# Seven gathered tiles of the second layer collected by ScalarE, row by row

## What was changed

In each of seven rounds of three chunks, GpSimd leaves out the last tile of the third chunk. ScalarE loads that tile's 128 row numbers as one line, reads them into registers some at a time (`ROWS_AT` says how many in which group) and starts one transfer of one row for each, into `stage`. When all have landed and the place in `xsrc` is free, one transfer copies `stage` there; TensorE waits for it. The windows of four groups lie in two buffers, side by side in the narrow branch.

```diff
+AIDED = (CH - XB) // XB
+AID_AT = 2 * XB - 1
+ROWS_AT = [5, 7, 5, 6, 7, 6, 6, 7]
+def first_row(turn, g):
+    before = 0 if turn == 0 else ROWS_AT[GC - 1] + (turn - 1) * sum(ROWS_AT)
+    at = before + (0 if turn == 0 else sum(ROWS_AT[0:g]))
+    return at, max(0, min(ROWS_AT[g], P - at))
...
-        window = [sb(f"window{g}", [P, 3 * TG, P], bf16) for g in range(GS)]
+        window = [sb(f"window{g}", [P, 3 * TG, P], bf16) for g in range(GS // 2)]
+        stage = sb("stage", [P, 2 * P])
+        line = sb("line", [1, P], i32)
...
-                            sp.dma_start(window[q][:, 0, :], ...
+                            sp.dma_start(window[q % 2][:, q // 2, :], ...
...
-                        for i in range(g * TG, g * TG + TG - (SHORT if ends else 0)):
+                        aided = L.n == 2 and not isinstance(c, int) and b == AID_AT % XB and g == GC - 1
+                        for i in range(g * TG, g * TG + TG - (SHORT if ends else aided)):
                             pool.indirect_dma_start(
...
+                    if L.n == 2 and aid is not None:
+                        aided_rows(*aid, c, g)
+                def aided_rows(turn, u, begins, c, g):
+                    if turn == 2 and g == GC - 3 and begins:
+                        act.dma_start(line[:, :], idxR[bass.ds(u + 1, 1), :]).then_inc(L.line_in, 16)
+                    if turn == 2 and g == GC - 2 and reached(u, 0):
+                        act.wait_ge(L.rows_in, u * (16 * P) + 16 * P)
+                        act.wait_ge(L.num_made, c * GC - GC)
+                        act.dma_start(xsrc[AID_AT % XB][:, TC - 1, :], stage[:, :]).then_inc(L.aided_in, 16)
+                    if turn == 2 and g == GC - 1 and begins:
+                        above(act, L.aided_in, u * 16 + 16)
+                        act.wait_ge(L.line_in, u * 16 + 32)
+                        act.sem_inc(act_passed, 1)
+                    turn, begun = (0, begins) if turn == 2 and g == GC - 1 else (turn + 1, reached(u, 0))
+                    at, count = first_row(turn, g)
+                    if not begun or count == 0:
+                        return
+                    _, rows = nc.values_load_multi_w_load_instructions(
+                        line[0:1, at:at + count], engines=(ACT_,), min_val=0, max_val=N - 1,
+                        skip_runtime_bounds_check_because=IN_RANGE)
+                    for p, row in enumerate(rows):
+                        act.dma_start(stage[at + p:at + p + 1, :], L.table[bass.ds(row, 1), :]).then_inc(L.rows_in, 16)
...
+                        if L.n == 2 and b == AID_AT % XB and g == GC - 1:
+                            above(pe, L.aided_in, rounds * 16)
+                            pe.sem_inc(pe_passed, 1)
+                            earlier = (L.uses_before[b] + 1) * (16 * TG)
+                            pe.wait_ge(L.gathered[b][g], rounds * (16 * (TG - 1)) + earlier)
```

More of the change, by code:

```diff
@@ L29 @@
 SHORT = NT - TILES
+AIDED = (CH - XB) // XB
+AID_AT = 2 * XB - 1
+IN_RANGE = "src lies in [0, N)"
+ROWS_AT = [5, 7, 5, 6, 7, 6, 6, 7]
[3 more added lines that the diff above has]
+    return at, max(0, min(ROWS_AT[g], P - at))
 class Layer:
@@ L76, in __init__ @@
         self.slab_stored = sem(f"slab_stored{n}")
+        self.line_in = sem(f"line_in{n}")
+        self.rows_in = sem(f"rows_in{n}")
+        self.aided_in = sem(f"aided_in{n}")
         self.proj_stored = sem(f"proj_stored{n}")
@@ L115, in above, with program @@
         eng.wait_ge(sem, value)
-def program(nc, eT, xT, xrows, idxC, dstT, dstC, dst8, ends, w_fij1, w_ni1, w_nj1, w_node1, attn1,
+def program(nc, eT, xT, xrows, idxC, idxR, dstT, dstC, dst8, ends, w_fij1, w_ni1, w_nj1, w_node1, attn1,
             w_fij2, w_ni2, w_nj2, w_node2, attn2, out):
@@ L121, in program @@
     ALU, ACT = mybir.AluOpType, mybir.ActivationFunctionType
-    PE_, DVE_, SP_ = mybir.EngineType.PE, mybir.EngineType.DVE, mybir.EngineType.SP
+    DVE_, SP_, ACT_ = mybir.EngineType.DVE, mybir.EngineType.SP, mybir.EngineType.Activation
     proj = [nc.dram_tensor(f"proj{n}", [NP, 3 * D], bf16, kind="Internal").ap() for n in (1, 2)]
@@ L256, in program @@
         pe_passed, dve_passed, pool_passed = sem("pe_passed"), sem("dve_passed"), sem("pool_passed")
-        sp_passed = sem("sp_passed")
+        sp_passed, act_passed = sem("sp_passed"), sem("act_passed")
         const_in = sem("const_in")
@@ L424, in chunk @@
                         if narrow:
-                            sp.dma_start(window[q][:, 0, :], L.proj.rearrange("n (h d) -> (n h) d", h=3)[
+                            sp.dma_start(window[q % 2][:, q // 2, :], L.proj.rearrange("n (h d) -> (n h) d", h=3)[
                                 bass.ds(first[g], P), :]).then_inc(L.loaded[q], 16)
@@ L428, in chunk @@
                             first = first_nodes(base_row, n * TG, TG, N)
+                            above(sp, L.z_made, n - 1)
+                            sp.sem_inc(sp_passed, 1)
                             for i in range(TG):
-                                sp.dma_start(window[q][:, 3 * i:3 * i + 3, :].rearrange("p h d -> p (h d)"),
+                                sp.dma_start(window[q % 2][:, 3 * i:3 * i + 3, :].rearrange("p h d -> p (h d)"),
                                              L.proj[bass.ds(first[i], P), :]).then_inc(L.loaded[q], 16)
@@ L616, in layer, with slot @@
             def layer(L, narrow):
-                def slot(c, g, front, soft):
+                def slot(c, g, front, soft, aid):
                     n, s = c * GC + g, g % 2
@@ L642, in copy_rows, with turn @@
                     nc.scalar.copy(xsT[s][:, :], bXT[:, :]).then_inc(L.xt_copied, 1)
-                def turn(c, front, soft):
+                def turn(c, front, soft, aid=None):
                     for g in range(GC):
-                        slot(c, g, front, soft)
+                        slot(c, g, front, soft, aid)
                 def whole_slab(k):
@@ L658, in layer @@
                     copy_rows(0, 0)
-                for c in range(4):
-                    turn(c, True, c >= 1)
-                with act.Fori(4, CH - 1) as c:
+                turn(0, True, False)
+                if L.n == 2:
+                    act.wait_ge(L1.slab_stored, 16 * CH)
+                turn(1, True, True, (2, -1, True))
+                turn(2, True, True, (0, 0, False))
+                turn(3, True, True, (1, 0, False))
+                with act.Fori(0, AIDED - 1) as j:
+                    turn(j * XB + 4, True, True, (2, j, True))
+                    turn(j * XB + 5, True, True, (0, j + 1, False))
+                    turn(j * XB + 6, True, True, (1, j + 1, False))
+                c = (AIDED - 1) * XB + 4
+                turn(c, True, True, (2, AIDED - 1, False))
+                for c in range(c + 1, CH):
                     turn(c, True, True)
-                turn(CH - 1, True, True)
                 turn(CH, False, True)
@@ L727, in z_sum @@
                             short = SHORT * (L.n - 1 + (isinstance(c, int) and c == CH - 1))
-                        pe.wait_ge(L.gathered[b][g], uses * (16 * TG) - 16 * short)
+                        if L.n == 2 and b == AID_AT % XB and g == GC - 1:
[3 more added lines that the diff above has]
+                            pe.wait_ge(L.gathered[b][g], rounds * (16 * (TG - 1)) + earlier)
+                        else:
+                            pe.wait_ge(L.gathered[b][g], uses * (16 * TG) - 16 * short)
                         for i in range(TG):
@@ L733, in z_sum @@
                     if narrow:
-                        last = mm(bZ[s][:, :], window[q][:, 0, :], onehot[s][:, :], start=False, stop=True)
+                        last = mm(bZ[s][:, :], window[q % 2][:, q // 2, :], onehot[s][:, :], start=False, stop=True)
                     else:
@@ L737, in z_sum @@
                             for part in range(3):
-                                mm(bZ[s][:, i * P:i * P + P], window[q][:, 3 * i + part, :],
+                                mm(bZ[s][:, i * P:i * P + P], window[q % 2][:, 3 * i + part, :],
                                    onehot[s][:, i * P:i * P + P], start=False, stop=False, skip_group_check=True)
@@ L1260 @@
         "idxC": t(srcp.reshape(CH, TC, P).transpose(0, 2, 1)),
+        "idxR": t(srcp.reshape(CH, TC, P)[AID_AT:AID_AT + XB * AIDED:XB, TC - 1, :]),
         "dstT": t(dstp.reshape(NT, P).T),
```

## The computation

```python
def _egat_conv(x, e, src, dst, W_ni, W_nj, W_fij, W_node, attn):
    f = (x @ W_ni.T)[src] + (x @ W_nj.T)[dst] + e @ W_fij.T
    f = jax.nn.leaky_relu(f, negative_slope=0.2)
    score = f @ attn
    m = jax.ops.segment_max(score, dst, num_segments=N)
    a = jnp.exp(score - m[dst])
    a = a / jax.ops.segment_sum(a, dst, num_segments=N)[dst]
    h = x @ W_node.T
    return jax.ops.segment_sum(h[src] * a[:, None], dst, num_segments=N), f

h0, h1 = _egat_conv(x, edge_attr, src, dst, W1_ni, W1_nj, W1_fij, W1_node, attn1)
h0, h1 = relu(h0) + x, relu(h1) + edge_attr
h0b, _ = _egat_conv(h0, h1, src, dst, W2_ni, W2_nj, W2_fij, W2_node, attn2)
return layernorm(x + (h0b + x))
```

## The kernel as it stood

| what | value |
|---|---|
| time, median of 3 runs | 2190.16 us (2186.03 to 2194.22) |
| profiled execution: its time, its span | 2185.84 us, 2184.0 us |
| busy over the span: TensorE, VectorE, GpSimd, ScalarE | 1812.9, 1497.5, 1588.6, 421.8 us |
| chain that ended last | GpSimd gathers (L516) 54%, issue 18%, TensorE 14%, transfers 6%, VectorE 5% |
| busy from 1600 to 2000 us (second layer): TensorE, VectorE, GpSimd, ScalarE | 331.15, 256.13, 303.23, 86.73 us |
| TensorE's idle time before L730 until gathers land, 1300 to 2100 us | 116.4 us in 96 waits |
| gathers of the second layer | 831, the first at 1095.2 us, the last at 2139.6 us |

### Profiler output for the unedited kernel

One profiled execution on the slowest core, in us unless ns is written; L12 is line 12 of the kernel. 1 busy time (PEld: TensorE's weight loads), 2 busy tenths in 40 slices (PEclk: granted clock), 3 DMA queues, 4 the chain that ended last, 5 costly groups with the idle time before them and its releaser, 6 DMA issues.

```text
span 2184.0 us, 43046 instructions
## 1 busy us (share of the span) xinstructions
PE 1812.9 (83%) x10541; PEld 1243.9 (57%) x10696; DVE 1497.5 (69%) x5518; ACT 421.8 (19%) x844; POOL 1588.6 (73%) x1671
## 2 busy tenths in 40 slices
PE   5699889888888888888857788888788888878887
PEld 3366666555565666555634555555555555555566
DVE  6488888777777767777735666666666667657666
ACT  2221121111111111111111112222212222222221
POOL 7777777777777777777277777777777777777771
PEclk9899999998999889999979999999999999999988
DMA  9889998888888878888456666666666666666661
GB/s 318 258 269 279 281 288 279 260 251 250 266 253 259 253 244 263 258 255 255 141 172 189 192 200 196 195 198 196 192 199 195 195 193 200 194 189 203 195 198 44
DMA packets 349544, 486.65 MB, mean 223 GB/s; under 512 B 114284, under 2 KB 215188, under 8 KB 349454
## 3 DMA queue, kind: packets, MB, share of 16 engines
q1 hardware_dynamic: 236515, 248.47, 37.7%
q0 software_dynamic: 78752, 213.75, 33.7%
q10 hardware_dynamic: 34203, 23.55, 3.6%
HBM read 407.69 MB, written 81.38 MB: 224 GB/s over the span
## 4 chain that ended last, share of the span: by engine, by line
POOL 54%; issue 18%; PE 14%; DMA 6%; DVE 5%; ACTq 1%; POOLq 1%; DVEq 1%; ACT 0%; SPq 0%
POOL xsrc L516 54%; PE pair L761 4%; PE bSC L750 4%; PE pair L719 2%; DMA xsrc<-h_table,idx_slot 2%; DMA xsrc<-x_table,idx_slot 2%; DMA proj<-xsrc 2%; PE pair L730 1%; ACTq L551 1%; DVE amat L1055 1%; PE pair L734 1%; DVE fT L1168 1%; DVE h L1171 0%; PE pair L722 0%; PE bXT L795 0%
## 5 line engine op out<-in xcount | busy, mean ns | idle before, releaser
L516 POOL DMA_INDIRECT xsrc<-h_table,idx_slot x831 | 792.4, 954 | 295.8 <-issue 249.6
L516 POOL DMA_INDIRECT xsrc<-x_table,idx_slot x767 | 731.4, 954 | 234.5 <-issue 226.7
L622 ACT ACTIVATE zc<-pair 128x512 f32<-128x512 f32 x416 | 248.4, 597 | 1584.2 <-PE pair L734 1004.8
L719 PE MATMUL pair<-edge_in,wts 128*128 128x512 f32 x832 | 483.8, 665 | 18.6 <-DMA window<-proj 18.4
L730 PEld LDWEIGHTS pair<-ident,xsrc 128*128 128x128 f32 x1600 | 195.8, 149 | 527.9 <-DMA xsrc<-h_table,idx_slot 294.4
L750 PE MATMUL bSC<-fT,attn_at 128*32 128x128 f32 x3328 | 480.3, 292 | 17.2 <-issue 3.9
L1168 DVE TENSOR_TENSOR fT<-pair,zc 128x512 f32<-128x512 f32 x416 | 285.6, 687 | 267.7 <-ACT zc L622 266.7
L730 PE MATMUL pair<-ident,xsrc 128*128 128x128 f32 x1600 | 273.7, 297 | 234.4 <-DMA xsrc<-h_table,idx_slot 162.2
L761 PEld LDWEIGHTS pair<-amat,xsrc 128*128 128x128 f32 x3328 | 426.5, 198 | 63.2 <-issue 50.8
L761 PE MATMUL pair<-amat,xsrc 128*128 128x42 f32 x3328 | 458.9, 290 | 2.5 <-DVE amat L1051 2.3
L750 PEld LDWEIGHTS bSC<-fT,attn_at 128*32 128x32 f32 x3328 | 350.8, 116 | 112.4 <-issue 96.4
(11 more groups left out here) (148 smaller groups left out, 1273.2 us busy)
## 6 DMA issues: line engine op xcount, KB each, us to landing
edge_in<-eT SPq DMA_DIRECT2D x208, 256.0 KB
rel_bc<-relrow_g SPq DMA_DIRECT2D x416, 128.0 KB
h1T<-h SPq DMA_DIRECT2D x208, 256.0 KB
edge_in<-h1T SPq DMA_DIRECT2D x208, 256.0 KB
window<-proj SPq DMA_DIRECT2D x416, 32.0 KB
xsrc<-h_table,idx_slot POOLq DMA_INDIRECT x831
xsrc<-x_table,idx_slot POOLq DMA_INDIRECT x767
hx<-xT SPq DMA_DIRECT2D x48, 121.0 KB
```

The lines of the kernel that those rows point to most:

```text
L516: pool.indirect_dma_start(xsrc[b][:, i, 0:width], None, table, bass.IndirectOffsetOnAxis(ap=idx_slot[b][:, i:i + 1], axis=0)).then_inc(L.g ...
L622: nc.scalar.mul(zc[s][:, :], bZ[s][:, :], SLOPE).then_inc(L.z_scaled, 1)
L719: mm(bZ[s][:, :], fij, edge_in[q][:, :], start=True, stop=False)
```

## Forecast, written ahead of the run

The prediction took GpSimd's back-to-back gathers in the second layer as the limit; seven fewer at 1.25 us each save 8.8 us, with row transfers on ScalarE adding nothing, giving 2182 us, between 2174 and 2200 us.

## Measured

Run time stayed within half a per cent, down by 0.37%.

The changed kernel takes 2183.24 us (median of 6 runs, 2179.0 to 2186.2) against 2193.64 us for the kernel before in the same comparison: a ratio of 0.9963, with a 95% interval of 0.9949 to 0.9976. That is 8.1 us (0.37% of 2193.64 us) by the ratio, which is not the quotient of the two medians; the medians differ by 10.4 us. The forecast of 8.8 us lies between, and the time lies within 0.5% of before, which had the largest of the three chances.

The account below looks back on a forecast made before the run.

Parts of the forecast that it names:

- The forecast of 8.8 us: Second layer's steady loop: seven gathers fewer on GpSimd, 7 x 1.25 us = 8.8 us, or 0.4%, off the time.
- the three chances: Whole kernel: 0.24 for faster by over 0.5%, 0.58 for within 0.5%, 0.18 for slower by over 0.5%.
- GpSimd's gathers set the pace of the second layer: Second layer: indirect gathers run back to back on GpSimd, one per 1.25 us (0.95 work, 0.30 issue), without buffer waits.
- ScalarE has room for the rows: ScalarE, 24 groups: 28 us own work plus 67 us of row transfers, 95 of 119 us; GpSimd stays the limit.
- slower outcome: Register loads raise a row to 0.75 us; ScalarE needs 124 us per 24 groups, about 2216 us total; slower's chance 0.18.
- A scaling may come late without costing time: ScalarE, groups with rows: a scaled group may come one group late, about 5.0 us, before TensorE must wait.
- The windows in two buffers: Narrow branch: they change nothing, since each of the four groups still gets its own 128 columns.

## Looking back

### Why the prediction was right, and which of its terms were off

**GpSimd's gathers set the pace of the second layer: shown.** This is the main cause of the measured 8.1 us (ratio 0.9963, 0.9949 to 0.9976). In the steady part of the second layer the chain of waits consists of gathers 1.25 us apart, before and after the change. The kernel with the seven gathers left out and nothing put in their place has the same gain: 2181.14 us, 0.9965 (0.9952 to 0.9977) of the 2189.19 us that the kernel before took beside it. With 28 gathers left out it was 2155.54 us, 33.6 us less, 1.20 us for each. The prediction's sum of 7 x 1.25 = 8.8 us (2190.16 us less 8.8 us is 2181.4 us, which it gave as 2182 us) was a matter of counting the gathers and reading their spacing (0.95 us busy and 0.30 us of issue), not the busy time alone. Seven gathers can't tell the two apart, as the interval of the gain is 5.3 to 11.2 us and busy time alone would make 6.7 us; the 28 can, as their interval gives 1.00 to 1.36 us for each.

The Trainium skill, page "Trainium Kernel Development and Optimization", section "Key Constraints", says that transfers issued from ScalarE, SyncE and GpSimd run on the same 16 DMA engines and that "issuing from several engines concurrently only saves the sequencer's issue time". The trace fits this: what was saved is GpSimd's time for seven gathers, while the mean busy share of the DMA engines from 1200 to 2000 us was 0.68 before and 0.69 after.

**ScalarE has room for the rows: right in the outcome, with a row sized too small and an overlap left out.** The prediction gave a row 0.52 us, the spacing of SyncE's transfers, put rows in all 24 groups, and added ScalarE's own work of 28 us to 67 us of rows: 95 of the 119 us that 24 groups last. Rows are in 21 of them. Measured, a row's transfer holds the queue for 0.41 us (2.82 us for seven; 0.235 us each, plus address arithmetic and gaps), but a group's row numbers first take 1.51 us to come into registers, which is 0.25 us for each of 6.1 rows (147 loads for 896 rows). A row is 0.66 us in all, and a group of seven rows and a scaling, put at 4.2 us, took 4.73 us. The prediction had the register load only in its way to a slower time, at 0.75 us a row, a figure for which it showed no line of the profile.

What made up for it is that ScalarE's work and its queue overlap: a scaling of 0.60 us began at 1344.39 us, and the load of the next row numbers ran from 1344.41 us. Counted from each load to the last transfer of its group, the queue was held for 86 us of a round (three chunks, 24 groups) in the changed kernel, and 18 of the 26 us of ScalarE's own work in that time ran meanwhile. Together this is 94 us. So that the prediction's sum of 95 us is near it is luck: the rows were 19 us too low, and the work was counted in full although two thirds of it were hidden. Its slower outcome, 28 + 96 = 124 us, counted the work in full as well.

On the register load, the Trainium skill, page "Runtime: NRT & Kernel Launch", section "Instruction fetch mechanics", puts a TENSOR_LOAD at about 200 ns a register even in bulk. The trace agrees: loads of five, six and seven numbers took 1.30, 1.51 and 1.72 us in the median, 0.21 us for each further number.

**A scaling may come late without costing time: shown.** The prediction allowed a scaling one group of lateness. With the rows, scalings waited 188.8 us for ScalarE's own queue between 1300 and 2100 us, and 4.3 us in the kernel without rows, at the same total time. With the rows alone and all gathers kept the kernel took 2189.74 us, 1.0006 of before (0.9995 to 1.0018). In the same stretch TensorE had been waiting for gathers anyway: 116.4 us ahead of its transposes before, 88.4 us after. That this wait is what took up the lateness is argued from these two numbers.

**The slower outcome was a real danger: shown, with the margin estimated.** The prediction's way to a slower time was a ScalarE queue that needs longer for 24 groups than they last. With four more row transfers in each group that has rows, 212 for a tile instead of 128, the kernel took 2270.09 us, 1.0368 of before (1.0343 to 1.0393). GpSimd then waited 93.5 us for chunk buffers instead of 1.2 us: ScalarE's scalings waited 421.8 us for its own queue between 1300 and 2100 us instead of 188.8 us, TensorE's sums came late, buffers came free late, and the gathers waited. Counted as above, queue and work together took 119 us of a round, as long as 24 groups last at GpSimd's pace. The extra transfers added 28 us to a round and 12 us came out at the end, so the margin of the changed kernel is about 15 us by this estimate, less than the 25 us between 94 and 119. How much of the 87 us is due to TensorE's lower granted clock, 0.84 against 0.92 from 1200 to 2000 us, stays open.

**The windows in two buffers: no effect seen.** They stood in every kernel that was run beside the one before, and weren't tried by themselves. The kernel with windows and rows but all gathers has the time of before (1.0006), and the one with windows, without the seven gathers and without rows, has the gain that seven gathers explain (0.9965).

### What to carry to other kernels

When the chain is one queue that issues transfers back to back, moving n of them away is worth n times their start-to-start spacing, as long as the queue that takes them keeps its own period under that of the loop. Work out the taker's whole period for one turn: the load of addresses into registers belongs in it, and work of its engine that runs while the queue is busy doesn't. Here 128 row transfers a round were free and 212 cost 87 us.

### What the runs showed that was not expected

- Reading row numbers into registers took 1.51 us (median) for five to seven numbers, in each of 147 groups. In a group of seven it took 1.72 us, over half of the 2.82 us that the transfers themselves take.
- A one-row transfer of 1 KB cost ScalarE's queue less than a transfer of 32 to 256 KB cost SyncE's: 0.235 us against 0.33 us, and 0.39 us from start to start in the median against 0.52 us.
- A second transfer of a row whose number was already in use cost less: the four extra transfers of a group added 0.33 us each, and of the 896 ordinary row transfers of that kernel 588, as many as were added, were issued without the register operation that goes ahead of every one in the changed kernel.
- A scaling that began at 1511.63 us after 8.7 us of idle time, in a loop with a period of 5.0 us, left no mark on GpSimd: its gathers went on 1.25 us apart from 1504.37 to 1513.13 us.
